# First routing round after chunk two, as eight half tiles in pairs, in a fused state-space and mixture-of-experts kernel

## The chip, the core and the metric

The kernel runs on one core of a Trainium2 chip, as one program. The metric is the time of one execution in device microseconds; three executions of the kernel before gave 1133.33, 1133.35 and 1134.21 us.

The engines have queues of their own and meet at semaphores: TensorE (PE in the profile, its weight loads PEld), VectorE (DVE), ScalarE (ACT), GpSimd (POOL) and SyncE (SP), which issues most DMAs. An engine works its queue in order, so an instruction that waits holds everything behind it.

## The reference

The input is x, 4 x 1024 tokens of 256 features. Two layers follow, each added to its input after a layer norm:

```python
x = x + _layernorm(_L0_attn_ref(_layernorm(x), ...))
x = x + _layernorm(_L0_ffn_ref(_layernorm(x), ...))
```

The first layer is a state-space scan. For each of 256 channels and 16 states it computes s = A_t * s + Bx_t along a sequence of 1024 tokens, sums the 16 states, and gates and projects the sum. The second is a mixture of 8 experts, of which each token uses two:

```python
top_w, sel = jax.lax.top_k(probs, TOP_K)
h = jax.nn.gelu(jnp.einsum('th,ehf->tef', x_flat, W1) + b1[None], approximate=False)
y = jnp.einsum('tef,efh->teh', h, W2) + b2[None]
out = jnp.einsum('teh,te->th', y, combine)
sh = jax.nn.gelu(x_flat @ sW1 + sb1, approximate=False)
out = out + sh @ sW2 + sb2
```

The last two lines are the shared expert, which every token passes. All of it is in float32.

## The kernel before

**Chunks and steps.** The 4096 tokens are taken in 8 chunks of 512. `prep` makes a chunk's inputs to the scan (norm, projections, softplus), `main` scans it, `post` finishes it: C matrix, output projection, gate, norm, residual, second norm, transposes, router logits. A chunk has 32 scans on VectorE (L1503), each over 128 channels and 512 tokens for one state, and half as many spreads: a matmul (L1149) that copies a row of B to all partitions, in front of the multiplies with u (L1464). GpSimd sums the states (L1974). The ring S holds eight states.

**The order.** `timetable` (from line 104) writes one list of rows, PLAN, and every engine walks it and picks out its own instructions. One scan is one step of that list: 32 steps in a chunk. Beside the scan, each step takes some rows of `post` of the chunk before (when they come due stands in POST_AT, 27 entries for a chunk, the last of which posts the chunk's logits), of `prep` of the next (PREP_AT), one row of the routing, and a share of the side work: `pairs` is called CALLS[i] times in chunk i, or BUSY[i] times a chunk once a routing round is listed.

**The side work.** The second layer is cut into groups. A shared group ("s", i, q) is half a chunk, 256 tokens, through the shared expert. A tile ("t", m) is 256 rows of one expert, a pair of half tiles ("d", m) is two times 128 rows, each of its own expert. A group has four parts up (L1232 for shared, L1243 for a tile, L1255 for a pair, 32 matmuls for a group, 64 of half the columns for a pair), a gelu on ScalarE, and four parts down (L1276, 32 matmuls). A routed group is gathered first by GpSimd (L2007), turned by TensorE (L1219), and its turned rows are copied out of PSUM: by ScalarE in front of the row `widen` (L1869, the first BESIDE groups), by VectorE after it (L1630). After its down come the bias add on VectorE (`biased`, L1640), the weighting on ScalarE (`weighed`, L1854) and two scatters with addition by GpSimd (L2027). A shared group's output is copied to y by ScalarE (`down_out`, L1862) and stored. `pairs` takes two groups together until the scans end: shared ones first, then routed tiles, no half tiles. A call of it is one part, or one step of a rest: two calls for a turn and three behind it, four behind the gelu. Each outcome is put some steps later: the bias add 5 steps behind the down, the weighting 6, a shared copy 5, the scatter 10, the store 8. The shared groups of chunks 6 and 7 and all groups that are not done run after the scans, in `direct`, at which point all eight PSUM banks serve them.

**Routing rounds.** A routing round takes the tokens of the chunks since the last one and lists them by expert. There are three, at the ends of chunks 3, 5 and 8. A round waits until its last chunk's logits are posted; then VectorE ranks the tokens (top2, weigh, place, lines 1541 to 1588), GpSimd writes two tables for each block of 128 tokens by indirect DMA (L1996), some steps apart by TABLE_REST, VectorE picks the experts and rows of the tiles that are full by then (`select`, lines 1589 to 1622), and SP loads the row lists, one DMA for each tile or half tile (L2134, L2136). Five steps later the planner counts the round as listed. Rounds 0 and 1 hold only full tiles: TILES = [5, 13, 25], 25 tiles in all. What is left over becomes 21 half tiles of round 2. A routed group may start when the shared groups of its round's chunks are down and its rows and weights are in place by the planner's count.

```python
TILES = [-(-(2 * TC * n - E * 255) // 256) for n in ROUND_END]
while ROUND_END[r] - 1 not in posted:
    yield
calls = BUSY[i] if listed[0] else CALLS[i]
part(beside, calls * (k + 1) // 32 - calls * k // 32)
```

**Biases.** b2 of each expert has the shared sb2 added once by GpSimd at the first table; the sum goes through a tensor in memory, b2s_d, from where each unit's bias is loaded (L2160). For that reason a chunk's shared copy needs no bias. The accumulator's rows of chunks 6 and 7 start at zero.

In the plan before, round 0 is posted at step 26 of chunk 3, its 24 tables run from step 1 of chunk 4 to step 26 of chunk 5, and it is listed at step 3 of chunk 6. Round 1 is listed at step 23 of chunk 7. Tiles 0 to 3 run beside the scans; tile 4 has its up and tile 5 its turn there.

## Time and profile before

| | |
|---|---|
| executions | 1133.33, 1133.35, 1134.21 us; median 1133.35 |
| the profiled execution | 1129.01 us |
| its span, first to last instruction | 1127.2 us |
| mean granted TensorE clock | 0.958 of 2.4 GHz |
| busy: TensorE, VectorE, ScalarE, GpSimd | 997.3, 648.6, 649.9, 674.4 us |
| scans of chunk 0 begin | 34.5 us |
| scans of chunks 1 to 7 begin | 85.4, 152.3, 216.8, 286.3, 362.2, 433.6, 528.5 us |
| last scan ends | 604.1 us |

The profile is of one execution; its rows sum to its own span. The starts of the chunks are the first scan of each into Ssum on line 1503. A row of the waits says which engine stood, behind what, for how long in total, how many times and the longest. In the windows each engine's busy time in a stretch stands with the number of its instructions.

### The profile page before, as it was taken

What the parts mean: (1) busy time and instruction counts of PE and PEld (TensorE: products, weight loads), DVE (VectorE), ACT (ScalarE), POOL (GpSimd) and SP (SyncE); (2) the same over time, 40 slices, a digit from 0 to 9 for tenths busy, and PEclk for the clock granted to TensorE, in tenths of its full rate; (3) what the DMA queues carried; (4) which work ended last, traced back from release to release, by engine and by line L of the source; (5) the groups of instructions that cost most, each with busy time, mean ns of one, the idle gap of its engine ahead of it and who ended that gap; (6) DMA issues with size and microseconds to landing.
All of it is one profiled execution on the core that took longest, in us unless ns stands there. A gap on an engine that the chain in (4) does not pass through costs nothing.

```text
span 1127.2 us, 15583 instructions
## 1 busy us (share of the span) xinstructions
PE 997.3 (88%) x4732; PEld 805.0 (71%) x4732; DVE 648.6 (58%) x1120; ACT 649.9 (58%) x1276; POOL 674.4 (60%) x663
## 2 busy tenths in 40 slices
PE   7686588887878967979989999999999999999996
PEld 4323256565655745757867888899999999998885
DVE  7999999999998999887975441111111111100045
ACT  5886779989579879667774432233333333332244
POOL 2656779688589897887985457543333333332243
PEclk9798699999988989989999999999999999999998
DMA  6710110202002015142445596689999888886172
GB/s 204 249 38 1 38 38 20 75 1 94 1 19 76 20 39 160 57 131 71 117 111 176 155 337 145 148 240 328 311 322 308 285 268 268 272 269 193 24 214 94
DMA packets 142181, 166.73 MB, mean 148 GB/s; under 512 B 26465, under 2 KB 126993, under 8 KB 141953
## 3 DMA queue, kind: packets, MB, share of 16 engines
q1 hardware_dynamic: 126416, 147.01, 39.6%
q0 software_dynamic: 15680, 18.72, 8.8%
q8 instruction: 38, 0.62, 0.2%
q14 instruction: 47, 0.38, 0.1%
HBM read 140.52 MB, written 26.78 MB: 148 GB/s over the span
## 4 chain that ended last, share of the span: by engine, by line
PE 55%; POOL 14%; DVE 12%; issue 8%; ACT 8%; DVEq 0%; POOLq 0%; ACTq 0%
PE psum L1276 25%; PE psum L1243 14%; POOL Ssum L1974 8%; PE psum L1255 7%; DVE S L1503 5%; PE psum L1232 3%; ACT A L1799 2%; POOL list_d L1996 2%; DVE psum L1464 2%; PE psum L1219 1%; POOL gb L1982 1%; DVE Ssum L1503 1%; POOL scale L1893 1%; ACT hT L1875 1%; ACT nb L1684 1%
## 5 line engine op out<-in xcount | busy, mean ns | idle before, releaser
L1974 POOL TENSOR_TENSOR Ssum<-Ssum,S 128x512 f32<-128x512 f32 x217 | 273.8, 1287 | 55.8 <-DVE S L1503 54.8
L1276 PE MATMUL psum<-w,hT 128*128 128x256 f32 x1136 | 253.5, 381 | 2.3 <-issue 2.3
L2027 POOL DMA_INDIRECT acc_d<-y,ID x71 | 113.2, 1594 | 218.2 <-DMA acc_d<-y,ID 116.4
L1276 PEld LDWEIGHTS psum<-w,hT 128*128 128x128 f32 x1136 | 214.4, 191 | 32.2 <-issue 4.1
L1243 PE MATMUL psum<-XT,w 128*128 128x256 f32 x800 | 180.2, 382 | 3.6 <-issue 2.5
L1243 PEld LDWEIGHTS psum<-XT,w 128*128 128x128 f32 x800 | 152.2, 191 | 28.2 <-issue 5.2
L1799 ACT ACTIVATE A<-dts,nea 128x512 f32<-128x512 f32 x245 | 164.3, 715 | 9.1 <-DVE S L1503 8.4
L1464 DVE TENSOR_TENSOR psum<-us,psum 128x512 f32<-128x512 f32 x234 | 149.0, 681 | 30.7 <-PE psum L1149 28.4
L1854 ACT ACTIVATE y<-psum,ID 128x256 f32<-128x256 f32 x71 | 29.8, 471 | 215.7 <-DVE psum L1640 215.7
L1503 DVE TENSOR_TENSOR_SCAN S<-A,carry,psum 128x512 f32<-128x512 f32 x120 | 147.6, 1264 | 0.0
L1640 DVE TENSOR_TENSOR psum<-bb,psum 128x256 f32<-128x256 f32 x71 | 26.9, 424 | 190.9 <-PE psum L1276 190.9
L1503 DVE TENSOR_TENSOR_SCAN S<-A,psum 128x512 f32<-128x512 f32 x109 | 128.7, 1206 | 0.5
L1843 ACT ACTIVATE hT<-psum,bb 128x256 f32<-128x256 f32 x200 | 83.7, 470 | 75.6 <-PE psum L1243 75.3
L1232 PE MATMUL psum<-nT,s 128*128 128x256 f32 x512 | 120.5, 387 | 5.4 <-DVE dts L1447 4.5
L1276 PE MATMUL psum<-s,hT 128*128 128x256 f32 x512 | 120.8, 392 | 2.7 <-ACT hT L1875 2.7
L1630 DVE COPY XT<-psum 128x512 f32<-128x512 f32 x29 | 20.0, 691 | 173.9 <-PE psum L1219 173.8
L1149 PE MATMUL psum<-bst,SEL 96*128 96x512 bf16 x128 | 52.5, 413 | 74.4 <-DVE S L1503 61.7
L1276 PEld LDWEIGHTS psum<-s,hT 128*128 128x128 f32 x512 | 101.1, 198 | 20.1 <-issue 4.4
L1232 PEld LDWEIGHTS psum<-nT,s 128*128 128x128 f32 x512 | 98.4, 194 | 22.5 <-DVE dts L1447 5.5
L2007 POOL DMA_INDIRECT G<-xn_d,ID x71 | 70.8, 997 | 42.1 <-issue 17.3
L1149 PEld LDWEIGHTS psum<-bst,SEL 96*128 96x128 bf16 x128 | 13.0, 102 | 107.5 <-DVE S L1503 76.1
L1996 POOL DMA_INDIRECT list_d<-VAL,posi x64 | 63.9, 999 | 23.7 <-issue 10.1
(187 smaller groups left out, 1330.3 us busy)
## 6 DMA issues: line engine op xcount, KB each, us to landing
w<-W SPq DMA_DIRECT2D x92, 1024.0 KB, 7.0
bb<-b2s_d SPq DMA_DIRECT2D x46, 128.0 KB, 7.9
xnb<-x SPq DMA_DIRECT2D x16, 256.0 KB, 2.7
Xr<-x SPq DMA_DIRECT2D x16, 256.0 KB, 4.2
x_d<-gb SPq DMA_DIRECT2D x8, 512.0 KB, 3.2
xn_d<-nb SPq DMA_DIRECT2D x8, 512.0 KB, 3.1
X<-x_d SPq DMA_DIRECT2D x16, 256.0 KB, 8.8
ACC<-acc_d SPq DMA_DIRECT2D x16, 256.0 KB, 5.5
```

Of the source, the lines that this page charges most:

```text
L1232: t = eng.matmul(ps[:, 256 * f:256 * f + 256], s1[:, k, 128 * (2 * u + f):128 * (2 * u + f) + 128], nT[i % 3][:, k, 256 * q:256 * q + 256] ...
L1243: t = eng.matmul(ps[:, 256 * f:256 * f + 256], w1[SLOT["w1", unit]][:, k, 128 * (2 * u + f):128 * (2 * u + f) + 128], XT[at % 2][:, k, :], ...
L1255: t = eng.matmul(ps[:, 128 * f:128 * f + 128], w1[SLOT["w1", unit]][:, k, 128 * (f0 + f):128 * (f0 + f) + 128], XT[at % 2][:, k, 128 * hal ...
L1276: t = eng.matmul(bank(g)[:, 256 * k:256 * k + 256], hT[n % 2][:, f, 128 * k:128 * k + 128], w[:, f, :], start=f == 0, stop=f == 7)
L1464: eng.tensor_tensor(bb if c else UB, us[i % 2][:, c, :], bb, ALU.mult).then_inc(mult, 1)
L1503: eng.tensor_tensor_scan(to, factor, term, first, ALU.mult, ALU.add).then_inc(scan, 1)
L1799: eng.activation(to, dts[i % 2][:, c, :], ACT.Exp, scale=nea[:, c, n:n + 1]).then_inc(decay, 1)
L1843: t = eng.activation(hT[n % 2][:, 2 * u + f, :], ps[:, 256 * f:256 * f + 256], fn, bias=bias[:, 2 * u + f:2 * u + f + 1])
L1974: eng.tensor_tensor(to, to, of, ALU.add).then_inc(nsum, 1)
L1996: eng.indirect_dma_start(list_d, bass.IndirectOffsetOnAxis(ap=posi[:, at:at + 1].bitcast(u32), axis=0), VAL[:, 32 * (n // w) + first + n % ...
L2007: eng.indirect_dma_start(G[n % 2][:, k, :], None, xn_d[0:TC * ROUND_END[r], :], bass.IndirectOffsetOnAxis(ap=ID[:, col, 0:1].bitcast(u32), ...
L2027: eng.indirect_dma_start(acc_d, bass.IndirectOffsetOnAxis(ap=ID[:, col, 1:2].bitcast(u32), axis=0), y[n % NY][:, k, :], None, compute_op=A ...
```

## The change

Round 0 is at the end of chunk 2 instead of 3. It holds no tiles but eight half tiles, taken as four pairs ("d", 0 to 3), and `pairs` may take pairs of half tiles of rounds 0 and 1 as it takes tiles. TILES becomes [0, 9, 21], with 13 half tiles left for the last round; the number of rows is the same. `begun`, which counts the rows that are taken, counts in 128 instead of 256, so that `select` halves a count for tiles (three more ops in round 1). The tables of round 0 (16) stand three steps apart, those of round 1 (24) two or three, and a round is listed three steps after its id loads.

The copy of the turned rows is VectorE's throughout, and so is the output of the shared groups of chunks 0 to 5: two adds of sb2 (128x256 each) from PSUM into y, where ScalarE had one copy of 128x512. b2 is loaded as it is; the fold and b2s_d go. acc_d's rows of chunks 6 and 7 start from sb2, which SP waits for.

The rests of `pairs` are four behind a turn and six behind the gelu. The bias add follows its down at once, the weighting 4 steps later, the shared output 3, the store 4; the scatter comes 5 steps later, and the second one of a pair three steps behind the first. POST_AT and PREP_AT are new throughout: the last entry of a chunk in POST_AT, which posts the logits, was 22 to 26 and is 20 or 21; for post(1), which runs in chunk 2, it goes from 25 to 20, for post(4), in chunk 5, from 22 to 20. CALLS and BUSY are new as well.

```diff
-ROUND_END = [3, 5, 8]
-TILES = [-(-(2 * TC * n - E * 255) // 256) for n in ROUND_END]
-NT = TILES[-1]
-
...
-NHALF = (2 * T - 256 * NT + E * 127) // 128
+EARLY_HALVES = [8, 0, 0]
+TILES = []
+for n, halves in zip(ROUND_END, itertools.accumulate(EARLY_HALVES)):
+    taken = TILES[-1] if TILES else 0
+    TILES.append(taken if EARLY_HALVES[len(TILES)] else -(-(2 * TC * n - 128 * halves - E * 255) // 256))
+NT, NEARLY = TILES[-1], sum(EARLY_HALVES)
+NHALF = NEARLY + (2 * T - 256 * NT - 128 * NEARLY + E * 127) // 128
 NDUO = (NHALF + 1) // 2
+DUOS = [halves // 2 for halves in itertools.accumulate(EARLY_HALVES)]
...
-TABLE_REST = ((2, 3), (3, 2))
+TABLE_REST = ((3, 3), (2, 3))
...
+APART_BY = 3
...
-CALLS = [26, 21, 29, 30, 25, 32, 26, 26]
-BUSY = [58, 58, 58, 58, 38, 34, 67, 63]
...
+CALLS = [26, 32, 27, 29, 23, 35, 26, 26]
+BUSY = [58, 58, 58, 49, 61, 25, 65, 40]
...
             say("ids", n)
-            for _ in range(5 if r < NR - 1 else 4):
+            for _ in range(3 if r < NR - 1 else 4):
                 yield
             listed[0] += len(SETS[n])
...
             say("down", n, p, g)
             yield
         if groups[n][0] != "s":
-            later(0 if direct else 5, "biased", n, g)
-            later(1 if direct else 6, "weighed", n, g)
+            later(0 if direct else 0, "biased", n, g)
+            later(1 if direct else 4, "weighed", n, g)
         elif direct:
             say("down_out", n, g)
         else:
-            later(5, "down_out", n, g)
+            later(3, "down_out", n, g)
         summed.add(groups[n])
         if groups[n][0] != "s":
             downed.update(units(groups[n]))
-            later(3 if direct else 10, "scatter", n)
+            if direct or groups[n][0] == "t":
+                later(3 if direct else 5, "scatter", n, 0, 1)
+            else:
+                later(5, "scatter", n, 0)
+                later(5 + APART_BY, "scatter", n, 1)
         elif groups[n][1] < LATE:
-            later(2 if direct else 8, "store", n)
+            later(2 if direct else 4, "store", n)
     def turn(s):
...
             for _ in range(2):
-                tile = ready(taken[0]) and ROUTED[taken[0]][0] == "t"
+                tile = ready(taken[0]) and (ROUTED[taken[0]][0] == "t" or round_of(ROUTED[taken[0]]) < NR - 1)
                 if tile and (not waiting_s or two):
                     two.append(take(ROUTED[taken[0]]))
                     taken[0] += 1
                     yield from turn(taken[0] - 1)
-                    for _ in range(3):
+                    for _ in range(4):
                         yield
...
                 say("gelu", n, n == two[-1])
-            for _ in range(4):
+            for _ in range(6):
                 yield
             for n in two:
...
                 elif step == "select":
...
+                    if not half:
+                        one(select, eng.tensor_copy(fi, av))
+                        one(select, eng.tensor_scalar(fi, fi, 1, None, ALU.logical_shift_right))
+                        one(select, eng.tensor_copy(av, fi))
...
                 elif step == "turn_out":
                     n, g = a
-                    if n < BESIDE:
-                        continue
                     eng.wait_ge(full[BANK[g]], TURN[g])
                     if n >= 2:
...
                     n, g = a
                     _, i, q = GROUPS[n]
+                    eng.wait_ge(full[BANK[g]], TURN[g])
+                    if n == 0:
+                        eng.wait_ge(got_s, 64)
                     if i >= LATE:
-                        eng.wait_ge(full[BANK[g]], TURN[g])
                         eng.wait_ge(got_acc[i], 32)
                         to = ACC[2 * i + q]
                         eng.tensor_tensor(to.rearrange("p j d -> p (j d)"), to.rearrange("p j d -> p (j d)"), bank(g),
                                           ALU.add).then_inc(down_out, 1)
+                    else:
+                        wait_stored(eng, n - NY)
+                        for k in range(2):
+                            t = eng.tensor_tensor(y[n % NY][:, k, :], sb2t, bank(g)[:, 256 * k:256 * k + 256], ALU.add)
+                        t.then_inc(down_out, 1)
...
                     i, = a
                     for q in range(2):
...
-                elif step == "down_out":
-                    n, g = a
-                    if GROUPS[n][1] < LATE:
-                        ps = evacuate(g)
-                        wait_stored(eng, n - NY)
-                        eng.copy(y[n % NY].rearrange("p k d -> p (k d)"), ps).then_inc(shared_out, 1)
-                elif step == "turn_out":
-                    n, g = a
-                    if n < BESIDE:
-                        ps = evacuate(g)
-                        if n >= 2:
-                            eng.wait_ge(up_out, 4 * NTH[ROUTED[n - 2]] + 4)
-                        eng.copy(XT[n % 2].rearrange("p c t -> p (c t)"), ps).then_inc(turn_by_act, 1)
...
                     eng.wait_ge(up_out, 4 * n + 4)
...
                 elif step == "table":
                     r, n = a
-                    if r == n == 0:
-                        eng.wait_ge(got_s, 80)
-                        eng.tensor_tensor(bb2[0][0:E, :], bb2[0][0:E, :], sb2t[0:E, :], ALU.add).then_inc(folded, 1)
                     if n == 0:
...
                         ).then_inc(got_g[n % 2], 16)
                 elif step == "scatter":
-                    n, = a
+                    n, *parts_now = a
                     wait_whole(eng, n)
                     at, r = ROUTED.index(GROUPS[n]), round_of(GROUPS[n])
-                    if at:
+                    if 0 not in parts_now:
+                        pass
+                    elif at:
                         wait_stored(eng, NTH[ROUTED[at - 1]])
                     else:
                         eng.wait_ge(acc_set, 16)
-                    if at == 0 or round_of(ROUTED[at - 1]) < r:
+                    if 0 in parts_now and (at == 0 or round_of(ROUTED[at - 1]) < r):
                         for i in range(min(ROUND_END[r], LATE)):
                             for q in range(2):
                                 wait_stored(eng, NTH["s", i, q])
                     for k, col in enumerate(columns(GROUPS[n])):
+                        if k not in parts_now:
+                            continue
                         if k and GROUPS[n][0] == "d":
                             eng.wait_ge(st_y[n % NY], STORED[n] - 16)
                         eng.indirect_dma_start(
...
                         eng.dma_start(sb1t, sb1).then_inc(got_s, 16)
-                        eng.dma_start(sb2t[0:E, :], sb2.unsqueeze(0).to_broadcast([E, D])).then_inc(got_s, 16)
-                        eng.dma_start(bb2[0][0:E, :], b2).then_inc(got_s, 16)
+                        eng.dma_start(sb2t, sb2.unsqueeze(0).to_broadcast([128, D])).then_inc(got_s, 16)
...
-                        eng.dma_start(rows8(acc_d[TC * LATE:, :]), zeros.unsqueeze(1).to_broadcast([128, (T - TC * LATE) // 128 + 1, D])
+                        eng.wait_ge(got_s, 64)
+                        eng.dma_start(rows8(acc_d[TC * LATE:, :]), sb2t.unsqueeze(1).to_broadcast([128, (T - TC * LATE) // 128 + 1, D])
                                       ).then_inc(acc_set, 16)
                 elif step == "dbc_out":
                     i, g = a
...
                     eng.dma_start(rows8(acc_d[TC * i + 256 * q:TC * i + 256 * q + 256, :]), y[n % NY]).then_inc(st_sh[n % NY], 16)
                 elif step == "ids":
                     n, = a
-                    if n == 0:
-                        eng.wait_ge(folded, 1)
-                        eng.dma_start(b2s_d, bb2[0][0:E, :]).then_inc(st_b, 16)
                     for unit in (u for group in SETS[n] for u in units(group)):
                         r = UNIT_ROUND[unit]
...
                         eng.wait_ge(tabled[r], 32 * len(ROUND[r]))
...
                     else:
...
-                        eng.wait_ge(st_b, 32)
-                        eng.dma_start(bb2[slot], b2s_d[bass.ds(e, 1)].to_broadcast([128, D])).then_inc(got_w[w][slot], 16)
+                        eng.dma_start(bb2[slot], b2[bass.ds(e, 1)].to_broadcast([128, D])).then_inc(got_w[w][slot], 16)
...
                     i, = a
                     if i == 0:
```

## Rows read from the trace of the kernel before

**Rows 1.** The page: span, then busy time, share and instructions of each engine.

```profile
span 1127.2 us, 15583 instructions
PE 997.3 (88%) x4732; PEld 805.0 (71%) x4732; DVE 648.6 (58%) x1120; ACT 649.9 (58%) x1276; POOL 674.4 (60%) x663
```

**Rows 2.** Windows: stretch, length, busy PE, PEld, DVE, ACT, POOL, clock, DMA share, GB/s.

```profile
85.40:433.60 348.20, 270.09 (x1095) 192.37 (x1094) 334.09 (x487) 280.54 (x488) 285.53 (x282) 0.91 0.11 36
433.60:604.10 170.50, 152.21 (x688) 122.32 (x687) 142.29 (x226) 121.56 (x212) 139.96 (x137) 0.97 0.39 111
...
362.20:433.60 71.40, 57.11 (x238) 41.41 (x237) 65.55 (x90) 58.61 (x102) 65.90 (x64) 0.93 0.10 31
433.60:528.50 94.90, 82.17 (x358) 64.45 (x357) 77.17 (x136) 70.20 (x121) 74.37 (x79) 0.95 0.37 114
528.50:604.10 75.60, 70.04 (x332) 57.88 (x331) 65.13 (x91) 51.37 (x91) 65.59 (x59) 1.00 0.41 108
...
640.00:1118.00 478.00, 476.89 (x2611) 429.70 (x2609) 80.61 (x228) 165.47 (x442) 190.34 (x171) 1.00 0.80 241
1118.00:1127.20 9.20, 0.28 (x2) 0.00 (x0) 2.79 (x7) 0.60 (x1) 1.33 (x4) 0.64 0.13 45
```

**Rows 3.** VectorE's waits for spreads in chunks 1 to 5, in 6, in 7.

```profile
DVE psum L1464 <- PE psum L1149: 4.2, 2, 2.5
...
DVE psum L1464 <- PE psum L1149: 14.7, 7, 4.9
...
DVE psum L1464 <- PE psum L1149: 9.4, 4, 3.5
```

**Rows 4.** VectorE's timeline: the last scan (start, length).

```profile
602.79 1.27 DVE L1503 TENSOR_TENSOR_SCAN S<-A,carry,psum 128x512 f32<-128x512 f32 x1
```

**Rows 5.** The chain that ended last: start, length, line, count.

```profile
618.60 13.94 PE psum L1276 x64
...
704.88 6.91 PE psum L1243 x32
712.22 6.91 PE psum L1276 x32
...
747.63 7.14 PE psum L1255 x64
```

**Rows 6.** Groups of instructions: busy us, mean ns, then idle time before them.

```profile
L1640 DVE TENSOR_TENSOR psum<-bb,psum 128x256 f32<-128x256 f32 x71 | 26.9, 424 | 190.9 <-PE psum L1276 190.9
...
L1630 DVE COPY XT<-psum 128x512 f32<-128x512 f32 x29 | 20.0, 691 | 173.9 <-PE psum L1219 173.8
...
L1862 ACT COPY y<-psum 128x512 f32<-128x512 f32 x12 | 6.9, 576 | 0.0
```

**Rows 7.** VectorE's timeline: a round twelve blocks wide, then one op eight wide.

```profile
276.49 0.07 DVE L1551 MEMSET M<- 128x8 f32 x1
...
280.16 0.17 DVE L1561 TENSOR_TENSOR dd<-q,psum 128x12 f32<-128x12 f32 x1
...
287.41 0.16 DVE L1570 TENSOR_SCALAR psum<-dd 128x12 f32<-128x12 f32 x1
...
290.28 0.16 DVE L1587 TENSOR_TENSOR C<-C,psum 128x8 f32<-128x8 f32 x1
...
447.43 0.23 DVE L1558 TENSOR_REDUCE psum<-psum 128x8 f32<-128x64 f32 x1
```

**Rows 8.** GpSimd's last table, SP's id loads; median us of DMAs to landing.

```profile
572.14 1.07 POOL L1996 DMA_INDIRECT list_d<-VAL,posi  x1 [0.17 <-POOL Ssum L1974]
...
579.10 8.88 SPq L2134 DMA_DIRECT2D ID<-list_d  x8
...
w<-W SPq DMA_DIRECT2D x92, 1024.0 KB, 7.0
...
G<-xn_d,ID POOLq DMA_INDIRECT x71, 5.6
acc_d<-y,ID POOLq DMA_INDIRECT x71, 6.9
```

More of the change, by code:

```diff
@@ L75, in round_of @@
     kind, m = group
-    return NR - 1 if kind == "d" else next(r for r in range(NR) if m < TILES[r])
+    return next((r for r in range(NR) if m < (DUOS if kind == "d" else TILES)[r]), NR - 1)
 def units(group):
@@ L98 @@
 SET = 3
-SETS = [ROUTED[a:b] for a, b in zip([0] + TILES, TILES[:-1])]
-SETS += [ROUTED[a:a + SET] for a in range(TILES[-2], len(ROUTED), SET)]
+SETS = [[group for group in ROUTED if round_of(group) == r] for r in range(NR - 1)]
+SETS += [ROUTED[a:a + SET] for a in range(sum(map(len, SETS)), len(ROUTED), SET)]
 SET_OF = {group: n for n, groups in enumerate(SETS) for group in groups}
@@ L658 @@
 SCALED_AT = [1, 6, NC]
-SELECTED = [19 * (r + 1) for r in range(NR)] + [19 * NR + 16]
+SELECTED = list(itertools.accumulate([19 if halves else 22 for halves in EARLY_HALVES] + [16]))
 def in_psum(m):
@@ L686, in whole @@
     if GROUPS[n][0] == "s":
-        late = GROUPS[n][1] >= LATE
-        return "down_out" if late else "shared_out", sum(group[0] == "s" and (group[1] >= LATE) == late for group in GROUPS[:n + 1])
+        return "down_out", sum(group[0] == "s" for group in GROUPS[:n + 1])
     return "weighed", ROUTED.index(GROUPS[n]) + 1
-def turned_by(n):
-    return ("turn_by_act", n + 1) if n < BESIDE else ("turn_out", n + 1 - BESIDE)
 def emptied(step, a):
@@ L753 @@
 PLAN, GROUPS = timetable()
-BESIDE = sum(row[0] == "turn_out" for row in PLAN[:PLAN.index(("widen",))])
 EMPTIED = {row[-1]: e for row in PLAN if (e := emptied(row[0], row[1:]))}
@@ L1619, in _ @@
                         one(select, eng.scalar_tensor_tensor(xx, xx, 0.0, av, ALU.max, ALU.min))
-                        one(select, eng.tensor_tensor(begun, begun, xx, ALU.add))
+                        one(select, eng.scalar_tensor_tensor(begun, xx, step_of, begun, ALU.mult, ALU.add))
                     assert done[select] == SELECTED[r]
```

68 lines of the change are left out of this document (35 added, 33 removed), and 28 rows, old and new, of tables (POST_AT, PREP_AT).

## The prediction

> **What bounds the kernel now.** I read the page first: TensorE is busy for 88% of the span, VectorE for 58% [rows 1]. That is a mean over two regimes, so next come the windows by stage [rows 2]. From 85.4 to 433.6 us (chunks 1 to 5) VectorE is busy 334.1 of 348.2 us and TensorE 270.1: VectorE bounds it. From 433.6 to 604.1 (chunks 6 and 7, when routed tiles run beside the scans) VectorE has 142.3 and TensorE 152.2 of 170.5: neither is full, each waits for the other. From 640 to 1118 TensorE is busy 476.9 of 478.0: the tail is TensorE's alone, and 9.2 us of result follow it. The waits say the same: VectorE's own wait for a spread matmul (L1464 behind L1149) is 4.2 us in chunks 1 to 5, 14.7 in chunk 6, 9.4 in chunk 7 [rows 3]. So the end is the end of the scans (last scan at 602.8 + 1.3 us [rows 4]) plus the TensorE work that is left then.
>
> **What is left after the scans.** A group's up or down is 32 matmuls, 6.91 us; a pair of half tiles takes 7.14 for its up; a turn takes the 0.43 us between an up's end and the down behind it [rows 5]. Count in half groups (one up or one down). Before: 25 tiles, 21 half tiles (10.5 pairs) and 16 shared groups. At the scans' end 12 shared groups and tiles 0 to 3 are done, tile 4 has its up, and the two downs of tiles 4 and 5 stand at 618.6 [rows 5]: 70 half groups remain.
> After: TILES becomes [0, 9, 21], 8 half tiles (4 pairs) form round 0, 13 later: the same 9,088 rows. What runs before the scans' end follows from the planner. One scan is one step; post(1) is posted at step 20 of chunk 2, so its round's first table stands at step 27, the 16 tables three steps apart end at step 8 of chunk 4, and the pairs are listed at step 15 there, 52 steps before the old place (step 3 of chunk 6). Round 1 waits for post(4), step 20 of chunk 5; its 24 tables (two or three steps apart) begin at 27, end at step 20 of chunk 7, and it is listed at step 27: too late for any of its nine tiles to start beside the scans. The calls given to the side work: 12 in chunk 1 after posting, 27, 29, then 11 + 32 in chunk 4, 25, 65, 40. A pair of shared groups costs 22 calls (8 up, 6 behind the gelu, 8 down), one with a pair of half tiles 28. Walking through: shared groups of chunks 0 to 2 by the start of chunk 4's second half, chunk 3's first with pair 0 across chunks 4 and 5, chunk 3's second with pair 1 across 5 and 6, pairs 2 and 3 in chunk 6, their last downs and chunk 5's two shared groups in chunk 7, ending at about step 27. So 12 shared groups and 4 pairs are done and nothing more: 71 half groups remain, one more than before. At the start of chunk 6 the remainder is 85 against 85.5. **An earlier round brings no routed work forward past the scans' end**; only where it stands changes.
>
> **The sum, part A: chunks 1 to 5.** Seven shared groups' outputs leave ScalarE (a 128x512 copy, 0.576 us) for VectorE, as two 128x256 adds; the nearest row is the bias add of the same shape, 0.424 us [rows 6]: 7 x 0.85 = 5.9 us. Two turns go to VectorE: 2 x 0.691 = 1.4 [rows 6]. One pair's bias adds, 0.85, come forward out of chunk 6. Round 1's top2, weigh and place come forward from chunk 6 into chunk 5, now twelve wide: 276.5 to 280.3 and 287.4 to 290.4, 6.9 us [rows 7]. Round 0's move within these chunks. VectorE's work grows by 15.0 to 349.1. Its idle time was 14.1; the lighter POOL in chunk 5 (2 or 3 tables instead of a dozen, 1.07 us each [rows 8]) saves some, the closer places of post and prep may cost some. I take 11, nearest to the 14.1 seen: 349.1 + 11 - 348.2 = **+11.9 us**. Bounds: idle 5 (+6) and idle 16 (+17).
>
> **Part B: chunks 6 and 7.** VectorE loses one round's top2 to place (8 wide, an op 0.23 us [rows 7], some 26 of them and their gaps about 6.2) and 0.9 of bias adds, gains five shared outputs (4.2), two turns (1.4) and three select ops (0.5): 142.3 becomes 141.3. TensorE loses 1.5 half groups (10.4), three turns (1.3) and a round's count matmuls (about 2): 152.2 becomes 138.5. Chunk 7 has 40 calls for 63 and becomes VectorE's; chunk 6 has 65 for 67 and stays crowded. VectorE's idle was 28.2; I take 15 in chunk 6 and 3 in chunk 7: 141.3 + 18 - 170.5 = **-11.2 us**. Bounds: idle 8 (-21) and idle 26 (-3).
>
> **Part C: after the scans.** One half group and two turns more: 6.9 + 0.9 = 7.8. Before, TensorE ran tile 5's up at the scans' end. Now the first routed tile starts cold: the last table is at step 20, the id loads started 7 us after the last table before and took 8.9 us for eight units [rows 8], so 10 for nine; a gather lands after 5.6 us, a weight load after 7.0 [rows 8]. With 2.15 us a step the rows are there about when the scans end, and the turned copy stands behind the first ymul: 3 us of idle TensorE. **+10.8 us**, bounds +7.8 (the gather is early) and +18 (the lists come late).
>
> **Edits costed at nothing.** 100 weight loads for 92: the 16 DMA engines are 0.10 to 0.41 busy there [rows 2]. SP now waits for the 2 MB of shared weights before it sets acc_d: nothing behind it on SP is due before chunk 1; without that cover it would be one more load's wait. ScalarE is relieved of 12 copies and 4 turns: the waits of VectorE that count name the spreads, not ScalarE's decays [rows 3], so nothing is won by it. The bias fold and its bounce through memory go: one small op and one small load. On POOL the pair's two scatters stand three steps apart, as the second waits for the first to land (6.9 us [rows 8]); behind it wait sums, whose ring holds eight states, so up to 2 us is hidden; without that each pair would hold the scans that long. The bias adds are placed no step behind the down instead of five: VectorE can stand there for TensorE, and its scans behind it; from nothing to one step (about 2.3 us) for each of four pairs, inside A's and B's bounds.
>
> Sum: 11.9 - 11.2 + 10.8 = **+11.5 us**. The profiled execution took 1129.0 (span 1127.2 and 1.8 around it), 4.3 under the median 1133.35; it becomes 1140.5, and on the median's scale 1144.9, so 1145.
>
> By the Trainium skill (Perfetto Trace Analysis, Identifying the Most-Contended Engine) the engine to spare is the one with the highest occupancy, and by the page that is TensorE, so work put on a VectorE that is 58% busy would cost nothing. By it A would be 0 and the sum -0.4. The stage rows speak against that for chunks 1 to 5, where VectorE is at 96%.
>
> **Rivals.**
> *No change (0.12).* VectorE's additions fall into its idle 14.1 + 28.2 us: A 0, B -11.2, C +10.8, 1133. The rule of the Trainium skill named above comes to this here. For it: the idle time is as large as the additions. Against: in A the additions do not stand where the idle time does.
> *Faster: the crowding goes (0.18).* With the routing block out of chunk 6 and fewer calls in 7, the spreads are never late: A idle 4 (+5), B idle 5 (-24), C +7.8: -11, 1122. It decides once the idle time of chunks 1 to 7 falls from 42 to below some 15 us, since 14 us of new VectorE work and C stand against it. For: 24 us of it have one releaser, L1149. Against: chunk 6 keeps 65 calls.
> *Late lists (0.10).* POOL's gathers stand ahead of its last sums and wait for the nine id loads; the sums, the final scans and the first routed up wait with them: C +18 to +25, 1155.
> *Round 0 comes too late for its pairs (0.08).* Tables or weights are late, two pairs slip behind the scans, four half groups or 28 us, partly paid back in chunks 6 and 7: 1160.
> My forecast has 0.52, with a range of its own from 1138 to 1153.
>
> **Range and chances.** About 0.2%, 2.3 us, is what a measurement of this kernel can tell from no change. Forecast, late lists and slipped pairs are slower: 0.70; same 0.12; faster 0.18. The low end, 1127, leaves out half of the faster case; the high end, 1162, takes in most of the two slow ones.
>
> **What would show it.** Right: chunk 5's end at 440 to 450 us; chunk 7 under 72 us with VectorE over 90% busy; no routed up before the last scan but the four pairs'; 71 half groups behind it. Wrong: chunks 1 to 5 at their old 348 us (A), chunk 6 under 85 us (B), a tile of round 1 begun beside the scans (C), or a hole over 5 us in TensorE at the scans' end.

## The result, and the profile after

The changed kernel took 1143.21 us in the median (1142.68 to 1144.38, 7 runs), the kernel before 1132.97 (1130.16 to 1134.21, 8 runs) beside it: a ratio of 1.0095, 95% interval 1.0084 to 1.0107. It is slower by 10.2 us. The prediction said 1145, slower.

The page of the changed kernel answers [rows 1]: TensorE has 32 us more busy time, VectorE 9, ScalarE 11 less. On the second profiles, read below, TensorE has only 7 us more (1017.7 against 1010.3).

```profile
span 1144.8 us, 15996 instructions
...
PE 1029.4 (90%) x4860; PEld 834.4 (73%) x4860; DVE 658.0 (57%) x1156; ACT 638.7 (56%) x1284; POOL 673.2 (59%) x662
```

This execution took 1146.56 us, 3.3 over its median, and the one of before 1129.01, 4 under its own. Their difference, 17.6, is not the effect. Both kernels were therefore profiled once more, each nearer to its median: before at 1134.29 us, after at 1144.49. These two differ by 10.2, as the medians do, and the stages below are theirs.

The windows of the kernel before, second execution (columns as in [rows 2]): chunks 1 to 5, chunk 6, chunk 7, and all that follows the last scan.

```profile
85.30:440.60 355.30, 282.66 (x1094) 202.45 (x1092) 334.60 (x486) 280.69 (x488) 285.57 (x282) 0.87 0.11 35
...
609.30:1132.40 523.10, 511.65 (x2768) 457.85 (x2766) 95.66 (x268) 185.16 (x475) 206.22 (x191) 0.99 0.78 232
...
440.60:533.70 93.10, 82.31 (x358) 64.94 (x359) 77.10 (x136) 70.79 (x122) 74.37 (x79) 0.95 0.38 116
533.70:609.30 75.60, 70.04 (x332) 57.87 (x331) 65.13 (x91) 51.38 (x91) 65.56 (x59) 1.00 0.43 109
```

The same windows of the changed kernel, second execution.

```profile
86.20:447.20 361.00, 282.91 (x1142) 204.70 (x1140) 344.59 (x531) 281.09 (x494) 291.49 (x286) 0.86 0.20 62
...
447.20:536.70 89.50, 85.82 (x434) 69.84 (x434) 73.74 (x121) 70.64 (x135) 71.09 (x73) 0.95 0.33 102
536.70:604.30 67.60, 60.63 (x290) 50.00 (x289) 64.47 (x90) 44.33 (x82) 57.36 (x54) 0.95 0.29 71
604.30:1142.70 538.40, 522.61 (x2814) 467.66 (x2813) 98.97 (x277) 179.16 (x472) 210.45 (x197) 0.99 0.78 233
```

Read the first two numbers of each line, length and TensorE, and the fourth, VectorE. Chunks 1 to 5 are 5.7 us longer (part A), chunks 6 and 7 together 11.6 shorter (B), what follows the scans 15.3 longer (C), and the scans of chunk 0 began 0.9 later. So **the scans end 5 us earlier, and TensorE needs 15 us more after them.** In chunks 1 to 5 VectorE has 10.0 us more work and 4.3 us less idle time (20.7 to 16.4). Behind the scans TensorE is busy 11.0 us longer and idle 4.3 us longer.

VectorE's waits in the changed kernel, second execution, in chunks 1 to 5, in 6 and in 7, which answer to [rows 3].

```profile
DVE psum L1465 <- PE psum L1150: 6.5, 7, 2.1
...
DVE psum L1465 <- PE psum L1150: 7.3, 4, 2.9
DVE XT L1635 <- PE psum L1220: 5.0, 2, 3.6
DVE psum L1645 <- PE psum L1277: 2.0, 1, 2.0
...
DVE psum L1465 <- PE psum L1150: 2.2, 2, 1.8
```

The waits for spreads in chunks 6 and 7 fall to 9.5 us, from 24.1 in [rows 3] and 22.4 in the second profile of the kernel before. Two new ones stand in chunk 6: the copy of the turned rows behind the turn (5.0) and a bias add that now follows its down at once (2.0).

The timeline of that execution: one routing round on VectorE (first and last row of top2, then of weigh to place), the last shared output, SP's id loads and GpSimd's gathers, and TensorE at the scans' end. A last bracket gives the idle time before a row and its releaser.

```profile
420.34 0.07 DVE L1552 MEMSET M<- 128x8 f32 x1
...
424.01 0.17 DVE L1562 TENSOR_TENSOR dd<-q,psum 128x12 f32<-128x12 f32 x1
...
434.07 0.16 DVE L1571 TENSOR_SCALAR psum<-dd 128x12 f32<-128x12 f32 x1
...
436.94 0.16 DVE L1588 TENSOR_TENSOR C<-C,psum 128x8 f32<-128x8 f32 x1
...
588.31 1.00 POOL L1992 DMA_INDIRECT list_d<-VAL,posi  x1 [0.17 <-POOL Ssum L1973]
...
593.12 10.34 SPq L2131 DMA_DIRECT2D ID<-list_d  x9
...
604.19 0.72 DVE L1660 TENSOR_TENSOR y<-sb2t,psum 128x256 f32<-128x256 f32 x2
...
605.07 1.03 POOL L2003 DMA_INDIRECT G<-xn_d,ID  x1 [4.07 <-DMA ID<-list_d]
...
599.38 7.07 PE L1277 MATMUL psum<-s,hT 128*128 128x256 f32 x32
606.38 1.98 PE L1168 MATMUL psum<-dbc,wc 16*128 16x512 f32 x4
612.42 1.08 PE L1220 MATMUL psum<-C,G 128*128 128x128 f32 x4 [4.06 <-DMA G<-xn_d,ID]
614.34 8.66 PE L1244 MATMUL psum<-XT,w 128*128 128x256 f32 x32 [0.83 <-issue]
```

The last table is written at 588.3 to 589.3, the nine id loads take until 603.5, the first gather is issued at 605.1 after GpSimd stood 4.07 us for the ids, and TensorE stands 4.06 us for the rows. Its first up then takes 8.66 us for 32 matmuls, at a granted clock of 0.82; from 623 to 636 us the clock is 1.00. Its window, with the columns of [rows 2]:

```profile
614.34:623.00 8.66, 8.66 (x33) 7.41 (x34) 2.46 (x5) 2.51 (x6) 1.85 (x2) 0.82 1.07 368
```

The hole and the slow up together are called the cold start below.

The chain of waits has the unchanged sizes of [rows 5]: an up and a pair's up.

```profile
626.89 6.91 PE psum L1244 x32
...
763.37 7.14 PE psum L1256 x64
```

What is left behind the scans can be counted from the rows that start after the last scan. Changed kernel, second execution: 1008 + 137 down matmuls, 672 of tile ups, 128 of shared ups and 672 of half width for pairs, (1008 + 137 + 672 + 128 + 336) / 32 = 71.28 half groups. Before: 1136 + 640 + 128 + 336 = 2240, that is 70.0. A slip in the section on the change and in the prediction is put right here: the last round holds 21 half tiles in both kernels, not 13 in the changed one (29 in all, 8 of them early); only with 21 do the rows add up to 9,088. The count of 71 had used 21.

### The profile page after: what moved, and what is told of

It reads as the page before. It is cut to its first block, busy times and chain, and to the rows that moved or that the text cites. A ratio compares the mean times of both kernels' runs of the same rounds, so it can differ in the third digit from the quotient of the medians.

```text
span 1144.8 us, 15996 instructions
## 1 busy us (share of the span) xinstructions
PE 1029.4 (90%) x4860; PEld 834.4 (73%) x4860; DVE 658.0 (57%) x1156; ACT 638.7 (56%) x1284; POOL 673.2 (59%) x662
## 4 chain that ended last, share of the span: by engine, by line
PE 56%; POOL 13%; DVE 10%; issue 9%; ACT 7%; DMA 1%; DVEq 0%; POOLq 0%; ACTq 0%
PE psum L1277 24%; PE psum L1244 13%; PE psum L1256 7%; POOL Ssum L1973 7%; PE psum L1233 4%; DVE S L1504 4%; ACT A L1811 2%; DVE psum L1465 1%; PE psum L1220 1%; PE psum L1199 1%; POOL gb L1981 1%; POOL list_d L1992 1%; PE psum L1138 1%; PE psum L1179 1%; POOL scale L1892 1%
## 5 line engine op out<-in xcount | busy, mean ns | idle before, releaser
L1244 PE MATMUL psum<-XT,w 128*128 128x256 f32 x672 | 151.3, 383 | 1.9 <-DVE XT L1635 1.1
L1244 PEld LDWEIGHTS psum<-XT,w 128*128 128x128 f32 x672 | 128.9, 192 | 20.2 <-DVE XT L1635 1.3
L1635 DVE COPY XT<-psum 128x512 f32<-128x512 f32 x35 | 24.1, 689 | 195.1 <-PE psum L1220 195.1
L1233 PE MATMUL psum<-nT,s 128*128 128x256 f32 x512 | 123.2, 396 | 0.2 <-DVE dts L1448 0.2
L1150 PE MATMUL psum<-bst,SEL 96*128 96x512 bf16 x128 | 54.9, 433 | 73.8 <-DVE S L1504 56.7
L1233 PEld LDWEIGHTS psum<-nT,s 128*128 128x128 f32 x512 | 102.3, 201 | 19.9 <-issue 3.8
L1256 PEld LDWEIGHTS psum<-XT,w 128*128 128x128 f32 x928 | 109.4, 196 | 4.3 <-ACT y L1866 1.3
L1855 ACT ACTIVATE hT<-psum,bb 128x256 f32<-128x256 f32 x168 | 70.1, 472 | 75.2 <-PE psum L1244 75.0
L1256 PE MATMUL psum<-XT,w 128*128 128x128 f32 x928 | 110.3, 280 | 1.4 <-ACT hT L1855 0.6
```

Source lines behind the costliest of these rows:

```text
L1150: eng.matmul(BB[m % 2], SEL[:, n:n + 1].to_broadcast([96, 128]), bst[i % 2], start=True, stop=True).then_inc(spread, 1)
L1233: t = eng.matmul(ps[:, 256 * f:256 * f + 256], s1[:, k, 128 * (2 * u + f):128 * (2 * u + f) + 128], nT[i % 3][:, k, 256 * q:256 * q + 256] ...
L1244: t = eng.matmul(ps[:, 256 * f:256 * f + 256], w1[SLOT["w1", unit]][:, k, 128 * (2 * u + f):128 * (2 * u + f) + 128], XT[at % 2][:, k, :], ...
L1256: t = eng.matmul(ps[:, 128 * f:128 * f + 128], w1[SLOT["w1", unit]][:, k, 128 * (f0 + f):128 * (f0 + f) + 128], XT[at % 2][:, k, 128 * hal ...
L1855: t = eng.activation(hT[n % 2][:, 2 * u + f, :], ps[:, 256 * f:256 * f + 256], fn, bias=bias[:, 2 * u + f:2 * u + f + 1])
```

## The experiments

Medians are in microseconds; the ratio is against runs of the kernel before on the same chip, in three groups of runs. In the first, that kernel had a median of 1131.54 (17 runs), in the second 1133.2 (9), in the third 1133.18 (17).

| run | median | ratio, 95% interval |
|---|---|---|
| shared outputs back on ScalarE | 1141.94 | 1.0095 (1.0071 to 1.0119) |
| turned rows back on ScalarE | 1143.36 | 1.0100 (1.0080 to 1.0119) |
| before, shared outputs on VectorE | 1135.27 | 1.0037 (1.0021 to 1.0053) |
| round 1's tables two steps apart | 1152.21 | 1.0176 (1.0154 to 1.0198) |
| the changed kernel again | 1143.40 | 1.0089 (1.0074 to 1.0105) |
| both back on ScalarE | 1143.57 | 1.0106 (1.0087 to 1.0126) |
| before, with the new places | 1186.30 | 1.0476 (1.0460 to 1.0492) |
| 70 half groups left, by budgets | 1163.92 | 1.0273 (1.0255 to 1.0291) |
| before again | 1131.80 | 0.9990 (0.9976 to 1.0004) |
| before, tile 4 left for later | 1154.12 | 1.0186 (1.0167 to 1.0205) |
| more work on VectorE | 1147.51 | 1.0134 (1.0118 to 1.0150) |
| lists early, same order | 1150.69 | 1.0160 (1.0142 to 1.0179) |

**Shared outputs back on ScalarE**, in the changed kernel (with the fold of sb2 into b2 and the zero rows that go with it).

```diff
-                        for k in range(2):
-                            t = eng.tensor_tensor(y[n % NY][:, k, :], sb2t, bank(g)[:, 256 * k:256 * k + 256], ALU.add)
-                        t.then_inc(down_out, 1)
...
+                        ps = evacuate(g)
+                        wait_stored(eng, n - NY)
+                        eng.copy(y[n % NY].rearrange("p k d -> p (k d)"), ps).then_inc(shared_out, 1)
```

> The changed kernel with the shared groups' outputs back on ScalarE (one copy of 128x512, sb2 folded into b2 again); the plan's order is unchanged. Theory (VectorE bounds chunks 1 to 5, so its 24 new adds of 0.42 us cost what they last there): seven groups' 5.9 us come back in chunks 1 to 5, some 2 us in chunk 7, little in the crowded chunk 6: 6 to 9 us under the changed kernel, 1134 to 1137. Rival (the adds fall into VectorE's idle time; the loss is elsewhere): 0 to 2 us, 1141 to 1143.

1141.94, 1 to 2 us less than the changed kernel, but its ratio, 1.0095, is the changed kernel's own, so no gain is shown. VectorE's work in chunks 1 to 5 was 4.9 us less than in the changed kernel's second execution, their length only 0.6 less. The price that part A set on these outputs did not hold here.

**Turned rows back on ScalarE**, in the changed kernel.

```diff
+                    if n < BESIDE:
+                        continue
...
+                        eng.copy(XT[n % 2].rearrange("p c t -> p (c t)"), ps).then_inc(turn_by_act, 1)
```

> The changed kernel with the copies of the turned rows in front of the scans' end back on ScalarE. Theory by busy time alone: four copies of 0.69 us, of which those in chunks 4 and 5 count: 1 to 3 us less, 1140 to 1142. Rival (the copy on VectorE holds the scans while it waits for the turn: 5.1 us of VectorE's idle time in chunk 6 end at the turn's matmuls): those 5 us go as well and the crowding is not merely renamed, 5 to 8 us less, 1135 to 1138.

1143.36, no gain. The wait of 5 us for the turns in chunk 6 went, and the waits for spreads there grew to 13.0 us. VectorE stood either way.

**The kernel before with its shared outputs on VectorE**, the first diff the other way round.

> The kernel before with that one part of the change: shared outputs as two adds on VectorE, sb2 no longer folded, all else and the order as before. Theory: 6 to 9 us over the kernel before, 1139 to 1142, with chunks 1 to 5 some 5 us longer. Rival (absorbed by VectorE's idle time): within 2 us of before.

1135.27, some 4 us slower for 12 outputs. So the move costs something in the kernel before, about half of what was expected. Against the second profile of that kernel, chunks 1 to 5 have 4.8 us more VectorE work (339.4 against 334.6) and are 0.7 us longer; the rest of what this profile lost, 6.9 us, lies in chunks 6 and 7. It was the slowest of the 12 runs, so these 6.9 us are more than the effect.

**Round 1's tables two steps apart**, in the changed kernel: its list is ready 12 steps earlier.

```diff
-TABLE_REST = ((3, 3), (2, 3))
+TABLE_REST = ((3, 3), (2, 2))
```

> The changed kernel with round 1's tables two steps apart throughout (listed at step 15 of chunk 7 instead of 27), so that the first tile's rows and weights are in place when the scans end; the same groups run beside the scans. Theory (TensorE starts the tail cold, and its clock falls behind the hole): the hole of 3.5 us and part of the slow stretch behind it go, 3 to 6 us less, 1137 to 1140. Rival (the hole is made up later, or the tables crowd the scans as much): 0 to 1 us, or slower.

Slower by 9 us. The scans ended at about the same time (606.3 us; 604.3 and 606.2 in the changed kernel's two profiles), but 545.0 us followed instead of 538: tiles 0 and 1 were now taken two at a time with the rests of `pairs`, and these calls run on behind the scans, where TensorE stood 19.1 us instead of 15.8. Earlier lists alone changed the order, so this run could not price the cold start.

**The changed kernel again.**

> The changed kernel itself once more, beside the others on one chip: about 1.0095 of the kernel before. All theories expect that; it gives a second profile, so that what a single execution's clock does can be told from what the kernel does.

1143.40, ratio 1.0089. Its profile is the one read above.

**Both shared outputs and turned rows back on ScalarE**, in the changed kernel (both diffs together).

> The changed kernel with both the shared outputs and the turned rows' copies back on ScalarE; what is left of the change is the early round in half tiles and the places. Theory of the prediction (some 13 us of new VectorE work cost what they last in chunks 1 to 5 and 7): 7 to 11 us under the changed kernel, near the kernel before. Second theory (the new work falls into stretches where VectorE would stand for TensorE anyway, and the loss lies behind the scans: 1.4 more half groups, the cold start, the half clock): 0 to 4 us less, still 1.006 to 1.009 of the kernel before.

1143.57, ratio 1.0106. Nothing came back. The windows show chunks 1 to 5, 6 and 7, and what follows the scans.

```profile
85.30:445.30 360.00, 286.11 (x1142) 207.22 (x1140) 339.21 (x515) 285.88 (x503) 291.87 (x287) 0.85 0.20 62
445.30:603.30 158.00, 144.14 (x723) 118.78 (x723) 135.53 (x201) 118.09 (x221) 128.62 (x126) 0.96 0.31 89
603.30:1141.50 538.20, 523.01 (x2814) 468.09 (x2813) 97.80 (x273) 179.78 (x473) 211.02 (x197) 0.99 0.77 233
```

And VectorE's wait for spreads in chunks 1 to 5:

```profile
DVE psum L1479 <- PE psum L1164: 12.1, 9, 3.7
```

Against the changed kernel VectorE has 5.4 us less work in chunks 1 to 5, and waits 5.6 us more for spreads (12.1 against 6.5). The stretch shortens by 1.0. In chunks 6 and 7 VectorE has 2.7 less and the stretch is 0.9 longer. Against the kernel before it is 4.7 longer, 10.7 shorter and 15.1 longer: +9.1 us, nearly the whole effect, **without the work that was moved from ScalarE to VectorE**.

**The kernel before with the changed kernel's places**: POST_AT and PREP_AT alone, one line of 16 shown.

```diff
-           [1, 1, 2, 2, 4, 4, 6, 7, 8, 9, 11, 13, 14, 15, 15, 16, 17, 17, 17, 17, 21, 21, 22, 22, 22, 25, 25],
+           [2, 2, 3, 3, 5, 5, 6, 6, 6, 7, 7, 7, 7, 7, 7, 7, 7, 9, 11, 15, 16, 17, 17, 17, 18, 18, 20],
```

> The kernel before with the changed kernel's places alone (round 1 listed 5 steps earlier, tile 4's up at step 26 and tile 5's at step 30 of chunk 7). If the places are neutral: within 3 us of before. If closer places make VectorE and GpSimd stand: 4 us or more over before, with more idle time of VectorE in chunks 1 to 5. If tile 5's up before the scans' end counts by the half-group arithmetic: up to 7 us less, behind the scans.

1186.3, slower by 53 us. VectorE's work was that of before to within 2 us, and its idle time 37.9 us in chunks 1 to 5 and 56.2 in 6 and 7.

```profile
85.30:459.40 374.10, 298.57 (x1116) 215.94 (x1115) 336.19 (x501) 287.28 (x498) 291.82 (x287) 0.84 0.12 38
459.40:658.00 198.60, 162.91 (x693) 130.51 (x692) 142.44 (x212) 118.40 (x210) 134.17 (x132) 0.90 0.32 89
```

The places are not neutral, but this run doesn't show what they cost in the changed kernel: they come with its own calls and rests, and here they met those of before. In the changed kernel the waits that they could have made are small (for post's projection, the wait of L1530 behind L1179, 1.3 us in chunks 1 to 5, where this run had 7.5).

**Tile 0's up beside the scans**, in the changed kernel.

```diff
-TABLE_REST = ((3, 3), (2, 3))
+TABLE_REST = ((3, 3), (2, 2))
...
-BUSY = [58, 58, 58, 49, 61, 25, 65, 40]
+BUSY = [58, 58, 58, 49, 61, 40, 60, 60]
```

> The changed kernel with round 1's tables in one step earlier and the budgets of the last three chunks raised to 40, 60 and 60, so that tile 0's up and the start of tile 1's stand beside the scans and 70 half groups remain behind them. Half-group arithmetic: the time behind the scans is 7 to 10 us shorter than the changed kernel's 536 to 539, the scans end at most 3 us later: 4 to 8 us less than the changed kernel. Rival (the paired form with its rests leaves TensorE idle behind the scans, as with the tables alone): no shorter.

1163.92. By the count above 69.0 half groups remained, 2.3 fewer than in the changed kernel, and what follows the scans shrank by 17.5 us (2.28 x 6.91 = 15.8). But the scans ended 39 us later, 12.7 of them in chunks 1 to 5.

```profile
86.10:459.80 373.70, 299.25 (x1233) 221.41 (x1232) 350.16 (x552) 292.83 (x517) 295.24 (x289) 0.85 0.21 67
459.80:643.60 183.80, 152.51 (x712) 124.30 (x710) 135.44 (x193) 110.58 (x206) 133.46 (x131) 0.91 0.35 99
643.60:1164.50 520.90, 506.92 (x2733) 453.78 (x2732) 96.08 (x272) 180.05 (x464) 201.53 (x189) 0.99 0.76 228
```

Its waits in chunks 6 and 7:

```profile
DVE psum L1465 <- PE psum L1150: 31.0, 8, 9.0
```

The arithmetic behind the scans is right and is not what decides. Pushed into the last three chunks, 2.3 half groups cost far more than 6.91 us each, and in chunks 6 and 7 the spreads come late.

**The kernel before again.**

> The kernel before once more: ratio 1.000. Its first profile had a granted clock of 0.958 and 4 us less than its median; this one gives the stages of an execution nearer to the median. If a lower clock explains the 4 us, chunks 1 to 5 are longer by some 3 us, at more half-clock time, and part A of the difference shrinks from 15 to about 10.

Ratio 0.999. Against the first profile of before, chunks 1 to 5 are 7.1 us longer (355.3 against 348.2) at a granted clock of 0.87 against 0.91 [rows 2], with the same VectorE work (334.60 and 334.09); what follows the scans is 523.1 us in both. Part A shrinks from 15 to 6 us, more than was expected. The run with tile 4 left, below, has the order of before up to chunk 6, and its chunks 1 to 5 take 355.4 us.

**Tile 4 left for behind the scans**, in the kernel before.

```diff
-BUSY = [58, 58, 58, 58, 38, 34, 67, 63]
+BUSY = [58, 58, 58, 58, 38, 34, 67, 56]
```

> The kernel before with the budget of chunk 7 lowered from 63 to 56 calls, so that tile 4's up is left for behind the scans: 71 half groups remain, as in the changed kernel, and nothing else is changed. Theory (half groups left behind the scans cost what they last, and VectorE wins back less of it while it stands for TensorE anyway): 7 to 11 us more behind the scans, chunk 7 shorter by 2 to 6, in all 3 to 7 us slower than before. Rival (a half group costs the same on either side of the scans' end): within 2 us of before.

1154.12, slower by 21 us, and neither theory said so. Only half a half group more was left (70.5), chunk 7 was 5.1 us longer, and 539.2 us followed the scans.

```profile
534.00:614.70 80.70, 70.23 (x313) 57.19 (x312) 64.44 (x90) 49.94 (x86) 63.54 (x57) 0.94 0.38 99
614.70:1153.90 539.20, 519.03 (x2787) 463.61 (x2785) 96.89 (x270) 187.06 (x479) 208.31 (x194) 0.99 0.77 226
```

TensorE's waits behind the scans:

```profile
PE psum L1190 <- ACT nb L1684: 3.7, 1, 3.7
PE psum L1276 <- issue: 3.3, 1, 3.3
```

Tiles 4 and 5 had been begun as a pair with rests, as tiles 0 and 1 in the run with the tables two steps apart, and their calls ran on behind the scans. They do so in the kernel before as well, but from a later place: there tile 4's up and tile 5's turn are done when the scans end, here half of that up and the turn stand behind. TensorE was idle behind the scans for 20.2 us, where the kernel before has 11.5. That the rests, with nothing to fill them, make the difference is read from the order; no run shows it by itself. So this run, too, prices an order and not a half group.

**More work on VectorE**, in the changed kernel: a sum over each shared output's bank that nobody reads.

```diff
+                        j = 2 * i + q
+                        eng.tensor_reduce(twice[:, j:j + 1], bank(g), AX.X, ALU.add)
                         for k in range(2):
```

> The changed kernel with one more VectorE operation for each of the 12 shared outputs: a sum over the same 128x512 of PSUM that nobody reads, estimated at 0.6 to 0.7 us each, so some 5 us in chunks 1 to 5 and 2 to 3 in 6 and 7. The prediction's pricing (VectorE's work costs what it lasts in chunks 1 to 5 and 7): 5 to 8 us slower than the changed kernel. The second theory (such work falls where VectorE would stand for a spread): 0 to 3 us slower.

1147.51, 4 us slower than the changed kernel (4 to 5 by the ratios), between the two. The added operations as a group, and the window of chunks 1 to 5:

```profile
L1661 DVE TENSOR_REDUCE twice<-psum 128x1 f32<-128x512 f32 x12 | 8.0, 667 | 0.0
```

```profile
85.60:449.50 363.90, 284.92 (x1141) 207.60 (x1140) 348.59 (x537) 281.79 (x494) 291.95 (x286) 0.85 0.20 61
```

By their means the operations add 8.0 us; with overlaps counted once VectorE has 5.8 us more up to the scans' end (348.59 + 140.03 against 344.59 + 138.21), and 4 of them show in the time.

**Lists early, the order unchanged**, in the changed kernel: two calls fewer keep the early lists from starting a tile beside the scans.

```diff
-TABLE_REST = ((3, 3), (2, 3))
+TABLE_REST = ((3, 3), (2, 2))
...
-BUSY = [58, 58, 58, 49, 61, 25, 65, 40]
+BUSY = [58, 58, 58, 49, 61, 25, 65, 38]
```

> The changed kernel with round 1's tables two steps apart throughout and 38 calls in chunk 7 for 40: round 1 is listed at step 15 of chunk 7, 12 steps earlier, its first two gathers stand at steps 16 and 17 instead of 28 and 29, but no tile starts before the scans' end, and behind it the order is the changed kernel's own. If the cold start costs what the prediction said (3 us of TensorE idle behind the scans because rows come late): that hole goes, and the time behind the scans falls by 2 to 4 us, 0 to 4 us in all. Rival (the hole is the turned copy and the order, not the lists): no change behind the scans; the tables that stand closer may lengthen chunk 6 by 1 to 3 us.

The timeline: the first gather is 25 us earlier, and TensorE goes from the last shared down to the first routed up with no wait for rows.

```profile
579.90 1.09 POOL L2003 DMA_INDIRECT G<-xn_d,ID  x1 [1.87 <-DMA ID<-list_d]
...
614.80 1.99 PE L1277 MATMUL psum<-s,hT 128*128 128x256 f32 x8
616.63 0.60 PE L1220 MATMUL psum<-C,G 128*128 128x128 f32 x4
617.13 1.97 PE L1179 MATMUL psum<-wout,nb 128*128 128x256 f32 x8
618.93 3.62 PE L1244 MATMUL psum<-XT,w 128*128 128x256 f32 x16
```

The window behind the scans:

```profile
604.60:1143.90 539.30, 528.52 (x2849) 472.86 (x2848) 98.90 (x277) 179.72 (x472) 209.16 (x194) 1.00 0.75 223
```

It is as long as the changed kernel's, though 72.4 half groups remain, 1.1 more (7.6 us). TensorE is idle for 10.8 us of it, against 15.8, and the clock is 1.00 against 0.99. So the cold start costs **5.0 us of idle time and some 2 us of slow matmuls**, and it comes from the lists. The kernel as a whole did not gain: its median is 7 us over the changed kernel's, while this profile, at 1145.75, is the shortest of its runs. Where its other runs lose is not shown.

## Why the prediction was right, point by point

**The signs and the total.** 11.9 - 11.2 + 10.8 = +11.5 was forecast; 5.7 - 11.6 + 15.3, with 0.9 of a later start, is +10.3 in the spans. The total is good because two terms were off in opposite directions, A by -6.2 and C by +4.5 us. That they nearly cancel is luck.

**Part A was too high: the step "VectorE's work grows by 15.0" is mis-sized, and the pricing behind it fell in part.** The work grew by 10.0. VectorE's idle time fell by 4.3, where 3.1 was put (14.1 to 11). By the rows of chunks 1 to 5, overlaps within a group counted once, 7 shared outputs took 5.1 us (5.9 priced), 2 turns 1.3 (1.4), the bias adds 0.7 (0.85), top2 to place 5.4 more than before (6.9), and `select` 2.3 less than before, a term that the sum did not have.

So three things make the 5 us. Mean durations of one instruction were taken as prices, and consecutive VectorE instructions overlap: the group below, from the changed kernel's second execution, has a mean of 404 ns, but two in a row took 0.72 us in the timeline above. That is 1 us.

```profile
L1660 DVE TENSOR_TENSOR y<-sb2t,psum 128x256 f32<-128x256 f32 x24 | 8.7, 404 | 0.0
```

Round 1's block was priced with the gaps between its operations (6.9 us, of which 6.0 are busy), and round 0's block, now eight wide instead of twelve, became 0.7 us shorter. And `select` had been held up in the kernel before. Two of its small operations are shown there, second execution, with GpSimd's beside them, and then the first of the two in the changed kernel, second execution, with the operation that GpSimd started next.

```profile
311.79 1.12 DVE L1598 CAST e<-fi 128x8 f32<-128x8 int32 x1
312.94 1.19 DVE L1602 TENSOR_TENSOR e<-e,C 128x8 f32<-128x8 f32 x1
...
311.59 1.29 POOL L1941 TENSOR_TENSOR xs<-dts,xs 128x511 f32<-128x511 f32 x1
312.84 1.27 POOL L1974 TENSOR_TENSOR Ssum<-Ssum,S 128x512 f32<-128x512 f32 x1
```

```profile
229.67 0.17 DVE L1604 CAST e<-fi 128x8 f32<-128x8 int32 x1
...
230.15 0.98 POOL L1992 DMA_INDIRECT list_d<-VAL,posi  x1 [1.50 <-DVE Ssum L1504]
```

Each of the two ended when GpSimd's operation did, at 312.9 and 314.1 us. In the changed kernel GpSimd had nothing running at that place, and the operation took 0.17 us.

Of the 10.0, the 5.4 us that the moves from ScalarE put on VectorE cost the stretch 1.0 (both back on ScalarE). Without them the stretch is 4.7 us longer than before and has 4.6 us more VectorE work, which comes forward from chunks 6 and 7. Whether that work costs the 4.7, or the new places and rests that stand beside it, no run shows. An engine at 95% of a stretch was thus not one whose every added microsecond shows: where it was relieved, the spread matmuls became the wait. Added on top, 5.8 us cost 4 to 5.

By the Trainium skill (Perfetto Trace Analysis, Identifying the Most-Contended Engine) the most contended engine is the one with the highest occupancy, and it is to be optimized first. The prediction drew from it that VectorE's additions would cost nothing. For the moves from ScalarE the runs come near to that: 8.1 us of work up to the scans' end (5.4 and 2.7) move that end by 0.1 (360.0 + 158.0 against 361.0 + 157.1). For work on VectorE in general they don't, as the added sums show. The sum of -0.4 was wrong all the same, since A has other terms than these and C was short.

**Part B was right in size**, -11.2 against -11.6, partly by luck. VectorE's work is 138.2 us where 141.3 was put: `select` fell by 1.1 us where 0.5 more was priced, and three of the ten shared adds stand behind the scans. Its idle time is 18.9 where 18 was put, and the stretch before was 168.7 us long in the second profile, not 170.5. TensorE lost less than was put (146.5 us busy for 138.5), in part because 86.0 half groups were left at the start of chunk 6 and not 85. Chunk 7 became VectorE's: 64.47 busy of 67.6 us, with 3.1 idle where 3 was put; chunk 6 has 15.8 idle where 15 was put. The wait that the prediction bounded at one step for each pair is there, 2.0 us for a bias add that follows its down at once. A second one, 5.0 us for the turns, it had not named.

**Part C was too low, at the step "3 us of idle TensorE" and at the count of one.** 71.28 half groups against 70.0 cost 8.8 us where 6.9 was put, as the last shared down ran 0.3 of a half group past the scans. The idle time grew by 4.3, and the first up, at a granted clock of 0.82, ran for 8.66 us instead of 6.91, 1.75 us that the sum did not have. Its reason had been the rows' lateness, and that is shown: the id loads took 10.3 us where 10 was put, GpSimd's gathers waited for them, and with lists 12 steps earlier the hole is gone.

**The rivals.** No change fell: A is not 0. The crowding did go (spread waits in chunks 6 and 7 from 22.4 to 9.5 us on the second profiles), but idle time in chunks 1 to 7 fell there from 47.2 to 35.3 us, far from the 15 at which that case decides. Late lists were met in mechanism, GpSimd's gather stood 4.07 us for the ids, and cost 7 us as priced by the run that removes them, inside C. Round 0 was not late: all four pairs were done by the scans' end.

**What would show it.** The last scan of chunk 5 gave way to chunk 6 at 447 and 448.5 us (440 to 450), chunk 7 took 67.6 and 66.6 us (under 72) with VectorE busy for 95 and 97% of it, no routed group but the four pairs ran before the last scan, and 71.3 half groups followed. The first of these signs tells little: in the second profile of the kernel before, chunk 5 ends at 440.6 us as well, and chunks 1 to 5 have 355.3 us there, not the 348 of the sign against A.

**What stays open.** How much of A the new places alone cost in the changed kernel: the run that put them into the kernel before met other calls. And why adding VectorE work to the changed kernel costs most of its length while taking it away gains almost nothing. A's 5.7 us itself is the difference of one execution of each kernel, and the same stretch differs by 7.1 and 2.1 us between two executions of one kernel. What follows the scans is firmer: it took 523.1 us in both profiles of before, 538.6 and 538.4 in the changed kernel's.

## What to carry to other kernels

Count what the engine of the last stage still has to do when the stage before ends: a change that reorders work ahead of that point can end it 5 us sooner and still lose 10, by one more unit and a cold start behind it. Price work on a nearly full engine by what it would stand for if it were relieved, and price pipelined instructions by the union of a run of them, not by the mean of one. Budgets, places and rests of a hand-made order are one set: each change of them that was tried cost 7 to 53 us.

## What the runs showed of the hardware that was not expected

The same program differs between executions by several microseconds in one stage alone. The two profiles of the kernel before took 1129.0 and 1134.3 us; VectorE's work in chunks 1 to 5 is 334.09 and 334.60 us, the length 348.2 and 355.3, the granted clock 0.91 and 0.87 (TensorE's records at the lower of its two levels, 1.2 GHz, cover 65 and 92 us of it), and behind the scans both take 523.1 us to a tenth. The changed kernel's two executions show the same, with a smaller difference: 363.1 us at 0.83 and 361.0 at 0.86. With one profile of each kernel, part A would have been read as 15 us instead of 6. The lower level also stood at the cold start: the turn behind the 4 us hole ran at a granted clock of 0.50, the first up took 8.66 us at 0.82, and a later one 6.91 (the clock was 1.00 from 623 us on).

Small VectorE operations that run beside GpSimd's can last until those end: in `select` of the kernel before, operations of 128x8 elements took 1.12, 1.19 and, in round 1, 3.61 us, and 0.17 where GpSimd had nothing running. What holds them is not shown.
